# Window attention behind a group norm: V by one copy and four DMAs, the residual on GpSimd, straight code, and both ends rebuilt

### What is the reference?

```python
def reference(x, Wqkv, bqkv, Wm, bm, rel_table):
    xn = group_norm(x, groups=32, eps=1e-5)         # per image, groups of 3 channels
    q, k, v = split(xn @ Wqkv + bqkv, 3, axis=-1)   # x as (B, G, P, D) = (32, 16, 16, 96)
    q = q.reshape(B, G, P, 3, 32) * 32 ** -0.5      # k and v likewise, unscaled
    attn = einsum('bgihd,bgjhd->bghij', q, k)
    bias = rel_table[REL_IDX].reshape(P, P, 3).transpose(2, 0, 1)
    attn = softmax(attn + bias, axis=-1)
    out = einsum('bghij,bgjhd->bgihd', attn, v).reshape(B, G, P, D)
    return x + (out @ Wm + bm)
```

### Which lines change?

V is copied once per chunk (`v_sb`, 128 partitions, with a column of ones already in place), and four DMAs from SBUF to SBUF on SyncE's queue spread it over the block diagonal of `v_bd`, whose layout now has the block index ahead. For the last two chunks the four engine copies stay, two of them on VectorE for chunk 14. The output product is copied out of PSUM by ScalarE (`y_sb`), and GpSimd adds the residual into one of four `y_out` slots; the last chunk is added by VectorE straight from PSUM in two halves. The loop is unrolled on all engines. At the start the first chunk comes in two halves, most of the first `rstd` is on VectorE, some constants are set elsewhere, and step 1 computes q first, in halves. At the end the last chunk's products go to separate banks in halves.

```diff
-        v_bd = sb("v_bd", [P, 2, NB, H, PPB * D + PPB])
+        v_sb = sb("v_sb", [P, 2, NB, H, D + 1])
+        v_bd = sb("v_bd", [P, 2, PPB, NB, H, D + 1])
-        y_out = sb("y_out", [P, 2, NB * C])
+        y_sb = sb("y_sb", [P, 2, NB * C])
+        y_out = sb("y_out", [P, Y_SLOTS, NB * C])
...
-            with eng.Fori(1, CHUNKS // X_SLOTS) as it:
+            for s in range(STEPS):
                 step(Step(s))
...
@@ SyncE: per step load, spread, store
+            def spread_v(st, d):
                 par = (st.s + d) % 2
+                sp.wait_ge(v_copied, st.n(d))
+                if st.after(d - 2):
+                    sp.wait_ge(pv_done, st.n(d - 2))
+                for j in range(PPB):
+                    rows = slice(j * PAIR, (j + 1) * PAIR)
+                    sp.dma_start(v_bd[rows, par, j, :, :, :].rearrange("k b h e -> k (b h e)"),
+                                 v_sb[rows, par, :, :, :].rearrange("k b h e -> k (b h e)")).then_inc(v_spread[par], 16)
...
+            sp.dma_start(first[:, 0:NB // 2, :], x_dram[0][:, 0:NB // 2, :]).then_inc(x_head_loaded, 16)
+            sp.dma_start(first[:, NB // 2:NB, :], x_dram[0][:, NB // 2:NB, :]).then_inc(x_loaded[0], 16)
...
@@ GpSimd: first in each step
+            def add_residual(st):
...
+                    pool.wait_ge(y_copied, st.n(-4))
+                    nc.gpsimd.tensor_tensor(y_out[:, slot, :], y_sb[:, st.s % 2, :], residual_x, ALU.add).then_inc(y_ready, 1)
...
@@ ScalarE: k2, xn, copy_y, V, exp, k1, q
+                    nc.scalar.copy(y_sb[:, par, :], y_ps).then_inc(y_copied, 1)
...
-                    for j in range(PPB):
-                        rows = slice(j * PAIR, (j + 1) * PAIR)
-                        last = nc.scalar.copy(v_bd[rows, par, :, :, j * D:(j + 1) * D], v_ps[rows])
-                    last.then_inc(v_ready, 1)
+                        nc.scalar.copy(v_sb[:, par, :, :, 0:D], v_ps).then_inc(v_copied, 1)
...
@@ VectorE
                 if not st.drains():
-                    residual(st)
                     scores_less_max(st)
...
+            def first_rstd():
...
@@ TensorE
-                    pe.wait_ge(v_ready, st.n(-3))
+                        pe.wait_ge(v_spread[par], st.uses(-3, 2, PPB))
...
+                    if st.at(STEPS - 1):
+                        for part in range(2):
+                            pe.wait_ge(o_ready, st.n(-4, part))
+                            if part == 1:
+                                pe.wait_ge(y_copied, CHUNKS - 1)
+                            for b in range(NB // 2):
+                                last = nc.tensor.matmul(y_tail_ps[part][:, b * C:(b + 1) * C], o[:, part * NB // 2 + b, :], w_m_sb[:, :],
+                                                        start=True, stop=True)
```

More of the change, by code:

```diff
@@ L116, in build_preact_window_attention @@
         ps_y = ps("ps_y", [P, 512])
-        ps_o = ps_ok[0:C, :, 0:PPB * D + PPB]
+        ps_o = ps_ok[0:C, :, 0:PPB * (D + 1)].rearrange("c b (j e) -> c b j e", e=D + 1)
+        o_tail = [bank[0:C, 0:NB // 2 * PPB * (D + 1)].rearrange("c (b j e) -> c b j e", b=NB // 2, e=D + 1)
+                  for bank in (ps_q, ps_v[:, :, :].rearrange("p b t -> p (b t)"))]
         ps_k1 = ps_ok[C:P, NB // 2:NB, :].rearrange("d b t -> d (b t)")
@@ L159, in build_preact_window_attention @@
         k2_ready = sem("k2_ready")
-        v_ready = sem("v_ready")
+        v_copied = sem("v_copied")
+        v_tail_low = sem("v_tail_low")
+        v_tail = sem("v_tail")
+        v_spread = [sem(f"v_spread{i}") for i in range(2)]
         s_done = sem("s_done")
@@ L176, in build_preact_window_attention, with __init__ @@
         class Step:
[L179 to L188, removed]
+            def __init__(self, s):
+                self.s = s
@@ L190, in at, with x_bank @@
             def at(self, *steps):
-                return self.it is None and self.s in steps
+                return self.s in steps
             def n(self, d, part=0):
-                return self.value(X_SLOTS, self.s + d + 1 + part)
+                return self.s + d + 1 + part
             def parts(self, d):
-                if self.it is None and self.s + d == CHUNKS - 1:
+                if self.s + d == CHUNKS - 1:
                     return [(0, 0, NB // 2), (1, NB // 2, NB)]
                 return [(0, 0, NB)]
+            def x_bank(self, d, i):
+                return v_bank if self.s + d == 0 and i == 1 else x_banks[(self.s + d) % 2]
@@ L216, in uses @@
-            def uses(self, d, slots):
-                return self.value(16 * X_SLOTS // slots, 16 * ((self.s + d) // slots + 1))
+                return (self.s + d - 1) * RSTD_STEPS + k
+            def uses(self, d, slots, parts=1):
+                return 16 * parts * ((self.s + d) // slots + 1)
             def chunk(self, d):
-                return self.s + d if self.it is None else self.it * X_SLOTS + (self.s + d)
+                return self.s + d
             def has(self, d):
-                return self.it is not None or 0 <= self.s + d < CHUNKS
+                return 0 <= self.s + d < CHUNKS
@@ L227, in drains @@
             def drains(self):
-                return self.it is None and self.s > CHUNKS
+                return self.s > CHUNKS
             def after(self, d):
[L233 to L238, removed]
-            with eng.Fori(1, CHUNKS // X_SLOTS) as it:
[L240 to L243, removed]
+                return self.s + d >= 0
@@ L244, in run_steps @@
+        def run_steps(step):
+            for s in range(STEPS):
                 step(Step(s))
@@ L268, in _ @@
             sp.dma_start(w_m_sb[C:C + 1, :], b_m.rearrange("(a n) -> a n", a=1)).then_inc(weights_loaded, 16)
-            for c in range(2, X_SLOTS + 1):
+            for c in range(2, X_SLOTS):
                 load(Step(c), 0)
[L271 to L274, removed]
-                    load(st, 1)
-                    store(st, -X_SLOTS)
[L277 to L284, removed]
+            sp.wait_ge(act_zeroed, 3)
+            sp.wait_ge(dve_consts, 6)
+            for s in range(2, STEPS):
+                st = Step(s)
+                if X_SLOTS <= s + 1 < CHUNKS:
+                    load(st, 1)
+                if st.at(3):
+                    sp.wait_ge(pool_zeroed, 2)
+                if st.has(-2) and not st.x_stays(-2):
+                    spread_v(st, -2)
+                if st.has(-X_SLOTS):
+                    store(st, -X_SLOTS)
+            for slot in range(Y_SLOTS):
+                sp.wait_ge(y_stored[slot], 16 * (CHUNKS // Y_SLOTS))
         @block.gpsimd
@@ L322, in mask_bias @@
                 pool.wait_ge(bias_masked, 2)
+            def add_residual(st):
+                if st.has(-4) and not st.added_in_place(-4):
+                    slot = (st.s - 4) % Y_SLOTS
+                    if st.x_stays(-4):
+                        residual_x = x_in[:, (st.s - 4) % X_SLOTS, :]
+                        pool.wait_ge(x_loaded[(st.s - 4) % X_SLOTS], st.uses(-4, X_SLOTS))
+                        pool.wait_ge(y_stored[slot], st.uses(-8, Y_SLOTS))
+                    else:
+                        residual_x = y_out[:, slot, :]
+                        pool.wait_ge(x_kept, st.n(-4))
+                    pool.wait_ge(y_copied, st.n(-4))
+                    pool.sem_inc(pool_waited, 1)
+                    nc.gpsimd.tensor_tensor(y_out[:, slot, :], y_sb[:, st.s % 2, :], residual_x, ALU.add).then_inc(y_ready, 1)
             def step(st):
-                if st.has(0):
+                add_residual(st)
+                if st.has(0) and not st.at(0):
                     par = st.s % 2
@@ L354, in step, with evacuate_k1, copy_y @@
                     pool.sem_inc(pool_waited, 1)
-                    nc.gpsimd.tensor_copy(y_out[:, par, :], x_in[:, (st.s - 2) % X_SLOTS, :]).then_inc(x_kept, 1)
-            run_steps(pool, step)
+                    nc.gpsimd.tensor_copy(y_out[:, slot, :], x_in[:, (st.s - 2) % X_SLOTS, :]).then_inc(x_kept, 1)
+            run_steps(step)
         @block.scalar
         def _(act):
-            def zero_slot(par):
+            act.wait_ge(dve_consts, 2)
+            for par in range(2):
                 nc.scalar.copy(k_bd[0:C, par, :, :, :].rearrange("c n h k -> c (n h k)"),
                                zero_t[0:C, :].broadcast_to([C, PAIRS * H * PAIR])).then_inc(act_zeroed, 1)
[L365 to L369, removed]
             act.wait_ge(pool_consts, 2 + GRID)
             nc.scalar.copy(rel_hot[:, :, WIN:PAIR], rel_hot[:, :, 0:WIN]).then_inc(hot_ready, 1)
-            zero_slot(1)
+            nc.scalar.copy(v_bd[:, 0, :, :, :, :].rearrange("p j b h e -> p (j b h e)"),
+                           zero_t[:, :].broadcast_to([P, PPB * NB * H * (D + 1)])).then_inc(act_zeroed, 1)
+            def evacuate_k1(st):
+                par = (st.s - 1) % 2
+                act.wait_ge(k1_done, st.n(-1))
+                if st.after(-3):
+                    act.wait_ge(s_done, st.n(-3))
```

(149 more changed lines are left out.)

110 lines of the change are left out of this document (71 added, 39 removed).

### What did one profiled run look like?

The page is one execution under the profiler, slowest core; times in us unless marked ns, Lnnn a source line. Parts: engine busy times, 40 slices in busy tenths (PEclk is TensorE's granted clock), DMA queues, the critical chain, the costliest instruction groups (busy, mean ns, idle before and its releaser), DMA issues.

```text
span 111.5 us, 4023 instructions
## 1 busy us (share of the span) xinstructions
PE 98.2 (88%) x1434; PEld 78.1 (70%) x1434; DVE 96.1 (86%) x276; ACT 97.9 (88%) x199; POOL 37.5 (34%) x111
## 2 busy tenths in 40 slices
PE   2998795898999999999999999999999998997880
PEld 2875544777777877878787777777787776775670
DVE  5852899699999999999999999999999999688960
ACT  7994799999999999999999999999999999999200
POOL 6742717060515142433324151506070705100000
PEclk9999999999999999999999999999999999999999
DMA  2630000203222132314050505050413102200034
GB/s 75 165 96 0 0 6 0 71 3 79 74 71 76 47 100 58 83 22 119 5 137 0 141 0 141 0 136 5 112 29 90 51 0 71 53 23 0 18 88 115
DMA packets 17191, 6.57 MB, mean 59 GB/s; under 512 B 17084, under 2 KB 17181, under 8 KB 17181
## 3 DMA queue, kind: packets, MB, share of 16 engines
q1 hardware_dynamic: 17180, 6.44, 21.9%
HBM read 3.30 MB, written 3.15 MB: 58 GB/s over the span
## 4 chain that ended last, share of the span: by engine, by line
ACT 65%; issue 17%; PE 6%; POOL 3%; DMA 2%; DVE 2%; ACTq 1%; POOLq 0%; DVEq 0%
ACT v_bd L405 23%; ACT xn_t L394 15%; ACT k_bd L423 8%; ACT expd L412 7%; ACT q_t L424 6%; ACT k_bd L383 5%; DMA x_in<-in_x_dram 2%; ACT k_bd L421 2%; PE ps_q L616 2%; POOL rstd L341 1%; PE ps_y L652 1%; PE ps_y L720 1%; POOL mean_sq L332 1%; PE ps_x L652 1%; PE ps_x L638 1%
## 5 line engine op out<-in xcount | busy, mean ns | idle before, releaser
L405 ACT COPY v_bd<-ps_v 32x384 f32<-32x384 f32 x64 | 29.9, 466 | 0.6
L736 PEld LDWEIGHTS ps_v<-w_qkv_sb,xn_t 128*128 128x128 f32 x128 | 16.7, 191 | 7.8 <-ACT v_bd L405 5.1
L332 POOL TENSOR_TENSOR mean_sq<-group_stats 96x2 f32<-96x2 f32 x16 | 4.5, 284 | 45.6 <-DVE group_stats L544 45.6
L672 PE MATMUL ps_s<-k_bd,q_t 128*32 128x96 f32 x496 | 13.6, 248 | 6.2 <-ACT k_bd L383 5.4
L731 PE MATMUL ps_q<-xn_t,w_qkv_sb 128*128 128x512 f32 x32 | 18.0, 644 | 0.0
L705 PE MATMUL ps_ok<-v_bd,exp_t 128*32 128x132 f32 x384 | 17.6, 278 | 0.4 <-DVE exp_t L563 0.4
L652 PE MATMUL ps_y<-w_m_sb,o_t 128*128 128x96 f32 x120 | 17.0, 284 | 0.5 <-DVE o_t L572 0.4
L652 PEld LDWEIGHTS ps_y<-w_m_sb,o_t 128*128 128x128 f32 x120 | 14.5, 191 | 4.0 <-DVE o_t L572 3.8
L687 PE MATMUL ps_ok<-xn_t,w_qkv_sb 128*32 128x512 f32 x32 | 16.7, 604 | 0.5 <-ACT xn_t L394 0.4
L394 ACT ACTIVATE xn_t<-ps_x,shift,rstd 96x256 f32<-96x256 f32 x32 | 16.2, 556 | 0.9 <-POOL shift L343 0.5
L736 PE MATMUL ps_v<-w_qkv_sb,xn_t 128*128 128x128 f32 x128 | 16.9, 275 | 0.0
(11 more groups left out here) (60 smaller groups left out, 146.6 us busy)
## 6 DMA issues: line engine op xcount, KB each, us to landing
x_in<-in_x_dram SPq DMA_DIRECT2D x16, 192.0 KB, 2.6
out_dram<-y_out SPq DMA_DIRECT2D x16, 192.0 KB, 2.2
w_qkv_sb<-in_L_conv_Wqkv_dram SPq DMA_DIRECT2D x1, 108.0 KB
w_m_sb<-in_L_conv_Wm_dram SPq DMA_DIRECT2D x1, 36.0 KB
rel_sb<-in_L_conv_rel_table_dram SPq DMA_DIRECT2D x1, 0.6 KB
w_qkv_sb<-in_L_conv_bqkv_dram SPq DMA_DIRECT2D x1, 1.1 KB
w_m_sb<-in_L_conv_bm_dram SPq DMA_DIRECT2D x1, 0.4 KB
```

The lines of the kernel that those rows point to most:

```text
L405: last = nc.scalar.copy(v_bd[rows, par, :, :, j * D:(j + 1) * D], v_ps[rows])
L672: last = nc.tensor.matmul(pair_s.rearrange("q h k -> q (h k)"), q_t[:, par, n, :], k_bd[:, par, n, :, :].rearrange("r h k -> r (h k)"), st ...
L736: last = nc.tensor.matmul(ps_v[:, b, :], xn_t[:, par, b * P:(b + 1) * P], w_qkv_sb[:, 2 * C - D:3 * C], start=True, stop=True)
```

### How fast was the old version?

| | before |
|---|---|
| median of 3 executions | 113.34 us (113.33 to 115.18) |
| profiled execution | 113.2 us, span 111.5 us |
| busy over the span | PE 98.2, VectorE (DVE) 96.1, ScalarE (ACT) 97.9, GpSimd (POOL) 37.5 us |
| busy in the steady stretch from 54 to 72 us | PE 17.30, DVE 17.17, ACT 17.44, POOL 6.45 us of 18 |
| busy in the last 15.5 us (96 to 111.5) | PE 10.87, DVE 10.55, ACT 7.52 us |
| chain that ended last | ACT 65%, issue 17%, PE 6%; ACT at `v_bd` L405 23% |
| DMA, issue to landing | x load of 192 KB 2.6 us, store of 192 KB 2.2 us; one issue on SyncE's queue 0.38 us |
| granted clock of TensorE | 1.0 (full) in every stretch |

### What was expected?

ScalarE bounded the 5.82 us step; after the change PE, in a loop with VectorE's division and transpositions, would set it. The terms summed as 113.3 - 5.6 - 1.1 - 0.9 = 105.7 us, between 103.2 and 109.5.

### Did it help?

Faster: a run takes 5.9% less time than it did.

| | before | after |
|---|---|---|
| median | 113.34 us | 106.91 us |
| single executions | 113.30 to 115.18 | 106.02, 106.23, 107.58, 109.70 |
| ratio to before | | 0.9407, interval 0.9287 to 0.9527 |
| profiled execution (span) | 113.2 us (111.5) | 109.7 us (108.0) |

The change makes the kernel 6.4 us faster by the medians.

The account below looks back on a forecast made before the run.

Parts of the forecast that it names:

- The steady part: Pipeline steps between start and end: about 0.4 us less per step, 5.6 us over some 14 steps.
- the start: Before the steady steps: the first normalisation, at 8.57 us before, comes about 1.1 us earlier.
- The main cause: Steady step of 5.82 us: ScalarE gives up 1.90 us of V copies, takes on two copies, keeps about 4.9 us.
- PE's floor: Steady step: PE keeps all its work, loses the 0.23 us scores wait and a little more, reaching 5.35 to 5.45 us.
- the straight code: Unrolled loop: should give nothing, since the steps at the loop's seams already take 5.82 us.
- The spread: V's DMAs: four issues, 1.5 us, plus landing of some 2.2, make 3.7 us; the product comes about 4.3 us after the copy.
- GpSimd's add: Residual add on GpSimd: a little more than its 0.51 us copy of that size, falling where it waits anyway.
- At the end: Last chunk: the halved output product removes most of the 0.85 us wait before the last add, about 0.9 us in all.
- The sum of 7.6 us: Whole kernel: gains of 5.6 us in steady steps, 1.1 at the start and 0.9 at the end, from 113.3 to 105.7.

### Why was the prediction right, and where its terms were off?

The prediction was 105.7 us, in a range of 103.2 to 109.5; the median is 106.91 us, after 113.34 before the change. That it came so near owes something to luck, as its terms were further off than its sum. The steady part gained less than was reckoned, and the start either gained more (1.7 us against 1.1) or, as in the profiled execution of 109.7 us, lost 1.2 us.

**The main cause, in the steady step, was foreseen.** The kernel became faster because one step of its pipeline fell from 5.82 to 5.46 us, where the prediction put PE's floor at 5.35 to 5.45. ScalarE had been the limit, with VectorE and PE close behind. The change relieved the first two together: ScalarE fell from 17.44 to 15.33 us of 18 in the steady stretch and from 65% to 5% of the chain that ended last. The prediction had PE, in a loop with VectorE, set the step. PE is busy for 17.80 of 18 us, and in a second trace of the changed kernel it has 67% of the chain. But the first trace has PE at 24% and VectorE at 25%, and there the chain runs on VectorE alone from 46.6 to 61.5 us, with steps of 5.45 and 5.46 us. So a chain through PE alone and one through VectorE alone both take about 5.46 us a step, and which of them binds was not tried. Both moves are needed, as the steps measured with each one put back show:

| V | residual | step | time |
|---|---|---|---|
| four ScalarE copies (kernel before) | VectorE | 5.82 us | 113.19 us |
| four ScalarE copies | ScalarE copy, GpSimd add | 6.19 us | 115.81 us |
| one copy, four DMAs | VectorE | 5.75 us | 110.28 us |
| one copy, four DMAs | ScalarE copy, GpSimd add | 5.46 us | 106.91 us |

The last three rows have the straight code and the rebuilt ends, the first has neither. The spread alone takes 0.07 us from the step, the residual's move alone adds 0.37, and the two together take 0.36. The spread made room on ScalarE, and the residual's move spent a part of it to relieve VectorE. With V back on ScalarE that engine is full again (17.46 of 18 us); with the residual back on VectorE, VectorE is (17.20) and has 62% of the chain.

**That the straight code gives nothing was right.** The kernel before, written out without its loop, took 113.44 us beside 113.52.

**The spread fits, and its terms were off.** The prediction reckoned 3.7 us from V's copy to the last landing, with 4.3 us to spend. Measured, the four issues take 2.42 us and not 1.5 (0.59 us each), a landing takes 2.1 us, and the product follows 4.87 us after the copy; with the last issue starting 1.8 us after the first, that is 3.9 us, and in most steps nobody waits. The Trainium skill (DMA: Bandwidth & Descriptors, section "Anatomy of one DMA — SWDGE (gpsimd) path") gives about 2.0 us of fixed time for a DMA issued through GpSimd, whatever its size. The landing of 2.1 us for 49.5 KB, issued here on SyncE's queue, is about as long.

**The gain of the steady part was mis-sized.** The prediction had 0.4 us over 14 steps, 5.6 us. At 0.36 us a step it would be 5.0, and some steps came late. Between the score products of the first chunk and those thirteen steps on, 4.17 us were gained in one trace of the changed kernel and 4.68 in another (75.83 us before, 71.66 and 71.15 after), where thirteen times 0.36 is 4.7. In the first trace four steps took 5.57 to 5.75 us, 0.8 us too long together, and the chain passes through two x loads that took 4.4 and 4.3 us to land. In the second the longest x load took 3.1 us, and late steps cost 0.2 us. The traffic beside these loads had grown: the DMA engines' share of the steady stretch went from 0.25 to 0.44 and an x load's median landing from 2.6 to 2.9 us. That the traffic is the cause was not shown. With eight slots for x the waits for x were gone, and in their place stood three waits for the spread V, 1.2 us in all (107.96 us), so earlier x loads do not cure the late steps. What delays the single landings stays open.

**GpSimd's add was mis-sized, without harm in the steady part.** The prediction had it a little over 0.51 us, the time of a one-input copy of that size. It takes 1.00 us. The Trainium skill (GPSIMD Engine Reference, section "Elementwise — side-by-side cycle accounting") puts an addition of two tensors at about 2.6 cycles of 1.2 GHz per element; an estimate from that page for 384 elements is 0.83 us before the dispatch. The measured 1.00 us is 0.17 us longer. The engine idles for 19 us ahead of these adds in all, so the step does not feel it.

**At the end, 0.3 to 0.7 us instead of 0.9.** From the last steady V copy to the end of the span it was 21.03 us and is 19.97. The difference of 1.06 us holds one more regular step's 0.36, which leaves 0.7. But ScalarE's copy of the output product now begins 0.35 us ahead of V's copy and moves it; counted from the score products (21.71 and 21.01 us) the end gains only 0.3 us. The halved last product does its part: the wait of 0.85 us before the last add is now 0.52 us before the first of two halves and none before the second. But the last add ends at 104.65 us, and the span at 108.0, 3.35 us later, where it was 2.64 us. GpSimd's slow add for the chunk before ends only at 104.69 us, and its store, issued at 104.72, stands in the queue ahead of the last one. That this order costs the difference was read from the trace and not tried.

**The start is the term that failed in the profiled execution.** The prediction said 1.1 us earlier. The first normalisation is indeed 0.98 us earlier (7.59 us against 8.57), but the first V copy is at 15.91 us where it was at 14.76, 1.15 us later. PE, slow from its first products at 1.1 us, stays at half rate until 13.3 us there: eight V products take 2.08 us instead of 1.05. With eight slots for x, which leaves PE's program as it is, PE was at full rate from 5.7 us on and the first V copy was at 13.10 us, so the start gains 1.7 us in one trace and loses 1.2 in the other. Taking the difference of 2.75 us from a traced execution of 109.18 us gives 106.4, near the lowest times, 106.02 to 106.23. That this start makes most of the 3.7 us by which single executions differ is arithmetic only, since no execution near 106 us was traced; those of 106.9 to 107.6 us are not explained. Nor need all of the spread belong to the change: in a second job eight of 18 executions of the kernel before took 114.95 to 116.54 us beside 113.14 to 113.57, and none of them was traced. With the bias products moved behind the next transpositions the half rate ended by 6.5 us in the trace, but the times stayed between 107.11 and 109.49 us, so what decides the rate was not settled.

The sum of 7.6 us was therefore 0.4 us more than the best executions gained over the kernel before's median (113.3 - 106.1 = 7.2) and 1.2 us more than the median did.

### What carries over to other kernels?

Where three engines are within 5% of each other, price the relief of each by the next limit behind it: here 1.4 us taken off ScalarE were worth 0.07 us a step alone, and 0.36 us together with 0.56 us taken off VectorE. A copy by DMA is nearly free when its landing fits between producer and consumer, but count its issues (0.6 us each here), leave room for a landing of nearly twice the median (3.7 against 2.0 us here), and look at what it does to the other transfers. Check a rebuilt start in more than one execution: its first V copy came 1.7 us earlier in one trace here and 1.2 us later in another, with PE at full and at half rate.

### What was not expected of the hardware?

- With the same program on PE, both traces of the changed kernel have PE at half rate until 13.3 us and that of the kernel with eight x slots only until 5.7 us, and the granted clock's column reads 1.00 all the same; only the durations (2.03 against 1.05 us for eight products) tell. From 1.0 to 5.7 us PE had been busy for 4.57 us in a trace of the first kind, and for 4.40 us in the second. The Trainium skill (TensorE: Matmul & The Clock Gate, section "Part 1: The HAM clock gate") says that the number of slow products at the start differs between runs of one kernel. No two traces of one kernel differ in it here; between these two kernels the difference is 2.75 us to the first V copy. The kernel before took 113.13 to 113.27 us in seven executions of one job and 113.14 to 116.54 in 18 of another; whether its start was the cause was not traced.
- An issue of a spread DMA of 49.5 KB takes 0.59 us of the queue's time, while the x load of 192 KB takes 0.38 us; single issues of the spread took up to 1.94 us. The store's issue rose from 0.39 to 0.58 us with the spread in the program, and with the spread alone taken out it was 0.38 us.
- Beside the extra traffic a landing that is 2.0 us in the median took up to 3.7 us in the kernel with eight x slots.
